# Stage two of a two-layer attention kernel as one unrolled sequence

### Which function is being tuned?

```python
x = x + L0_xattn(_layernorm(x), ctx)       # 4 batches, 256 rows of x, 1601 of ctx, 512 wide
x = x + L0_ffn(_layernorm(x))              # int4 weights, dequantised
x = x + L1_xattn(_layernorm(x), ctx)
x = x + L1_ffn(_layernorm(x))              # mixture of low-rank experts

def L0_xattn(Q, K):                        # 16 heads, latent width 32
    C_q, C_kv = Q @ Wq_d, K @ Wkv_d
    scores = einsum('bnhl,bkl->bhnk', (C_q @ W_qk).reshape(b, n, H, LKV), C_kv) / sqrt(LKV)
    attn = softmax(scores, axis=-1)
    return einsum('bhnk,bkhd->bnhd', attn, (C_kv @ Wv_u).reshape(b, nkv, H, HD))
def L0_ffn(x):                             # w = (weight_q - zero_point) * scale, groups of 128
    return einsum('bsi,oi->bso', x, w) + bias
```

### What was edited?

Stage one: buffers and loads of stage two's small inputs move into it. ScalarE issues them, and those of the int4 weights, behind its work on the first piece; the layer norm, the transposes and the latent queries of batch 0 are made there. Weight rows have four buffers in place of six, and the int4 weights are dequantised in place, from piece 3 on.

Stage two: the loop is unrolled. One generated order of all 16 groups (`course`) is followed by every engine. Whatever is neither score nor value step is an item of a ring over three PSUM banks. Value steps come in pairs, the probabilities have four buffers in place of two, and keys, values and x have two each. The work of `between` for batch e is put among the groups of batch e + 1; only the last batch has it behind (`after`). The first six maxima of each group stand before or behind the row of the group ahead of it. VectorE reads two ring items at each of three pauses within a layer norm.

```diff
+            def load_small():
+                act.dma_start(w0i[:, :, :], A["L0_ffn_weight_q"].rearrange("(a p) i -> p a i", p=P)).then_inc(w_0, 16)
...
+                act.dma_start(xa[:, :, :], A["x"][0].rearrange("(t p) d -> p t d", p=P)).then_inc(xa_in, 16)
+                act.dma_start(wqd[:, :, :], A["L0_xattn_Wq_d"].rearrange("(c p) n -> p c n", p=P)).then_inc(w_small, 16)
...
+                if n == 0:
+                    load_small()
...
-    NW = 6
+    NW = 4
...
-        pr = sb("pr", [P, 2, GC])
+        pr = sb("pr", [P, NPR, GC])
...
+    UNITS = [(0, 1), (2, 3), (4, 5), (6, 7), (8, 9), (10, 11), (12,)]
+    NPR = 4
+    LEAD = 6
...
+            extra, tail = {LEAD + 2: [("raise", s - 1)]} if s else {}, []
+            if g == 0 and e >= 0:
+                extra |= {20: [("xt", e, 0, 0)], 21: [("xt", e, 0, 1)], 23: [("a", b, 4)], 25: [("a", b, 5)],
+                          27: [("a", b, 6)], 29: [("a", b, 7)]}
+                tail = [("ffn", e, 0), ("ffn", e, 1)]
+            if g == 1 and e >= 0:
+                extra |= {18: [("xt", e, 1, 0)], 19: [("xt", e, 1, 1)], 23: [("q", e, 0)], 28: [("q", e, 1)]}
+                tail = [("q", e, 2)]
...
+        def before():
+            out = [("a", 0, 0), ("a", 0, 1)] + maxima(0, 0, 2)
+            for hp in range(2, 8):
+                out += [("a", 0, hp)] + maxima(0, 5 * hp - 8, 5 * hp - 3)
+            return out + [("row", 0)] + maxima(1, 0, LEAD)
...
+        def course(s):
+            main, row, tail = beside(s)
+            taken, given = [0], []
+            total = 2 * KT + 3 * (len(UNITS) - 2)
+
+            def some(share):
+                taken[0] += share
+                out = main[len(given):len(main) * taken[0] // total]
+                given.extend(out)
+                return out
+
+            for t in UNITS[0]:
+                yield "scores", s, t
+                yield from some(2)
+            for j, unit in enumerate(UNITS):
+                for t in UNITS[j + 1] if j + 1 < len(UNITS) else ():
+                    yield "scores", s, t
+                    yield from some(2)
+                for t in unit:
+                    yield "values", s, t
+                if j < len(UNITS) - 2:
+                    yield from some(3)
+                if j == len(UNITS) - 2:
+                    assert len(given) == len(main)
+                    yield from row
+            yield from tail
...
+            def ring_item(g):
+                n, out = at[g][0], bank_of(g)
+                if n >= RB:
+                    pe.wait_ge(*read(order[n - RB]))
```

More of the change, by code:

```diff
@@ L209, in groups @@
                 order += [g] + [("w", w) for w in ws[t:t + 1]]
+            if n == N - 3:
+                order += [("x", 0), ("x", 1)]
+            if n == N - 2:
+                order += [("cq",)]
             return order
@@ L293, in _ @@
             load(0)
-            for w in range(1, NW):
+            for w in range(1, F_Q):
                 load_w(w)
@@ L309, in _ @@
                     store_c(n - 1)
+                for w in weights_of(n + 1):
+                    load_w(w)
                 for t in range(TILES[p]):
@@ L340, in _ @@
                                           base=0, pattern=[[-1, P]], channel_multiplier=1))
+            ready.link(pool.memset(wvu[:, :, :, :], 0.0))
+            for h in range(2):
+                ready.link(pool.memset(wvu[64 * h + HD0:64 * h + HD0 + 1, :, h, HD0:HD0 + 1], 1.0))
             ready.link(pool.memset(xh[:, 1, :, XW - 1:XW].bitcast(F32), 0.0))
@@ L416, in turn_c, with turn_x, latent_queries @@
                 mm.then_inc(product, 1)
-            pe.wait_ge(const, 6)
+            def turn_x(half):
+                out = open_bank(("x", half))
+                pe.wait_ge(xa_done, 1)
+                for c in range(2):
+                    for t in range(TT):
+                        mm = pe.transpose(out[:, c * T + t * P:c * T + (t + 1) * P],
+                                          xa[:, t, (2 * half + c) * P:(2 * half + c + 1) * P], ident[:, :])
+                mm.then_inc(product, 1)
+            def latent_queries():
+                out = open_bank(("cq",))
+                pe.wait_ge(*read(("x", 1)))
+                pe.wait_ge(w_small, 16 * 9)
+                for c in range(DC):
+                    mm = pe.matmul(out[0:LQ, 0:T], wqd[:, c, :], xaT[:, c, :], start=(c == 0), stop=(c == DC - 1))
+                mm.then_inc(product, 1)
+            pe.wait_ge(const, 9)
             for n in range(N + 1):
@@ L571, in c_lo @@
                     .then_inc(done["dve"], 1)
[L573 to L591, removed]
@@ new lines, in _ @@
+            line = iter([(n, g) for n in range(N + 1) for g in groups(n)])
+            for n, g in line:
+                group(n, g)
+                if g == ("k", 2, 1):
+                    dve.wait_ge(xa_in, 16)
+                    layernorm(dve, Chain(dve, step_a, 0), xa, xa, ln["st"], ln["mv"], ln["v"], ln["t"], ln["u"], ln["y"],
+                              lambda: group(*next(line))).then_inc(xa_done, 1)
+                if n >= 3 and g[0] == "k" and g[2] == 2 and n <= 2 + DC:
+                    dequantise(n - 3)
@@ L670, in bank, with maxima @@
             return ps[:, i * BANK:i * BANK + n]
[L672 to L684, removed]
+        def maxima(s, first, end):
+            return [("max", s, i) for i in range(first, end)] if s < S else []
@@ new lines, in beside @@
+        def beside(s):
+            b, g = divmod(s, NG)
+            e, f = b - 1, b + 1
+            extra, tail = {LEAD + 2: [("raise", s - 1)]} if s else {}, []
[6 more added lines that the diff above has]
+                tail = [("q", e, 2)]
+            if g == 2 and e >= 0:
+                extra |= {12: [("q", e, 3)], 17: [("q", e, 4)]}
+                tail = [("q", e, 5)]
+            if g == 2 and f < B:
+                extra |= {20: [("xat", f, 0)], 21: [("xat", f, 1)], 24: [("cq", f)], 27: [("a", f, 0)], 30: [("a", f, 1)]}
+            if g == 3 and e >= 0:
+                extra |= {21: [("q", e, 6)], 27: [("q", e, 7)]}
+                tail = [("q", e, 8), ("q", e, 9)]
+            if g == 3 and f < B:
+                extra |= {12: [("a", f, 2)], 16: [("a", f, 3)]}
+            main, ahead = [], maxima(s + 2, 0, LEAD)
+            for i in range(LEAD, NI):
+                main += extra.get(i, []) + maxima(s + 1, i, i + 1)
+            if s + 1 == S:
+                return main, [], tail
+            return main, [("row", s + 1)] + ahead[:LEAD // 2], tail + ahead[LEAD // 2:]
@@ new lines, in items, with last_reader @@
+        def items():
+            yield from before()
+            for s in range(S):
+                yield from (w for w in course(s) if w[0] not in ("scores", "values"))
+            yield from after()
+        def last_reader(g):
+            if g[0] in ("xat", "cq") or g[0] == "q" and g[2] >= NQ or g[0] == "xt" and g[2:] == (0, 0):
+                return "act"
+            return "dve"
+        at, order, count = {}, [], {"act": 0, "dve": 0}
+        for g in items():
+            count[last_reader(g)] += g[0] != "row"
+            at[g] = (len(order), count[last_reader(g)])
+            order.append(g)
@@ L688, in latent_attention_and_ffn, with bank_of, turned, read @@
+        def bank_of(g):
+            return bank(M0 + at[g][0] % RB)
+        def turned(g):
+            return product, at[g][0] + 1
+        def read(g):
+            return (row_done, g[1] + 1) if g[0] == "row" else (done[last_reader(g)], at[g][1])
         qkv_slot = [u % 2 for u in range(NQ + NKL)] + [0] * TT
@@ new lines, in _ @@
+            load_rows(1, xa[:, :, :], xa_in)
+            load_keys(1)
+            load_rows(1, x[:, 1, :, :], x_in[1])
+            for b in range(1, B):
+                if b + 1 < B:
+                    sp.wait_ge(*turned(("xat", b, 1)))
+                    load_rows(b + 1, xa[:, :, :], xa_in)
+                    load_keys(b + 1)
+                store_x(b - 1)
+                if b + 1 < B:
+                    sp.wait_ge(x1_st, 16 * b)
+                    load_rows(b + 1, x[:, (b + 1) % 2, :, :], x_in[(b + 1) % 2])
+                store_qkv(b - 1)
@@ L841, in values, with scores @@
-            def values(e, g, kt):
-                n = g * KT + kt
-                if kt == 0:
-                    pe.wait_ge(o_done, ONE + e * NG + g)
-                if n == 0:
-                    pe.wait_ge(cv_in, ONE + (e + 1) * 32)
-                pe.wait_ge(exp_done, ONE + e * NG * KT + n + 1)
-                for half in range(2):
-                    mm = pe.matmul(bank(OB)[64 * half:64 * half + 64, :], cv[0:keys[kt], kt, :],
-                                   pr[0:keys[kt], n % 2, half * BANK:(half + 1) * BANK],
+            def scores(s, kt):
+                n, (b, g) = s * KT + kt, divmod(s, NG)
+                if kt == 0:
+                    pe.wait_ge(row_done, s + 1)
+                if kt == 0 and s == 0:
```

(211 more changed lines are left out.)

610 lines of the change are left out of this document (199 added, 411 removed).

### What did one profiled run look like?

The page is one execution under the profiler, slowest core; times in us unless marked ns, Lnnn a source line. Parts: engine busy times, 40 slices in busy tenths (PEclk is TensorE's granted clock), DMA queues, the critical chain, the costliest instruction groups (busy, mean ns, idle before and its releaser), DMA issues. The chain is left out here.

```text
span 2157.4 us, 25080 instructions
## 1 busy us (share of the span) xinstructions
PE 1956.8 (91%) x8690; PEld 1366.7 (63%) x8690; DVE 1132.7 (53%) x2097; ACT 941.3 (44%) x1614; POOL 650.4 (30%) x504
## 2 busy tenths in 40 slices
PE   7999959988996997899669999999999999999986
PEld 7999944437444743743536777766776777766762
DVE  2434316645654664564355666665556566564413
ACT  2323212441451344145126566655666466665550
POOL 0000000000000000000017676665666566765650
PEclk9999976998997998899769999999999999999985
DMA  5457640002000200200161222212322222211112
GB/s 177 156 176 240 182 105 1 1 16 76 27 0 25 93 0 15 76 18 1 59 175 42 71 67 71 58 42 68 81 71 71 51 80 71 55 48 53 30 30 92
DMA packets 109692, 149.38 MB, mean 69 GB/s; under 512 B 28777, under 2 KB 87529, under 8 KB 106510
## 3 DMA queue, kind: packets, MB, share of 16 engines
q1 hardware_dynamic: 101326, 143.79, 23.2%
q10 hardware_dynamic: 8256, 4.22, 0.8%
HBM read 96.52 MB, written 51.39 MB: 69 GB/s over the span
## 5 line engine op out<-in xcount | busy, mean ns | idle before, releaser
L1405 POOL TENSOR_TENSOR pl<-pf,ph 128x512 fp32r<-128x512 f32 (+1 forms) x480 | 639.9, 1352 | 349.9 <-ACT pf L1572 348.0
L1568 ACT ACTIVATE ph<-ps 128x512 fp32r<-128x512 f32 (+1 forms) x480 | 287.4, 599 | 350.4 <-PE ps L1476 349.7
L1631 DVE TENSOR_REDUCE pm<-ps 128x1 f32<-128x464 f32 (+1 forms) x512 | 321.1, 637 | 156.7 <-PE ps L1422 148.1
L1103 DVE TENSOR_REDUCE pm<-ps 128x1 f32<-128x400 f32 (+1 forms) x512 | 268.9, 569 | 140.4 <-PE ps L816 136.9
L1020 ACT ACTIVATE pr<-ps 128x1024 f32<-128x1024 f32 (+1 forms) x208 | 211.3, 1023 | 211.1 <-PE ps L834 210.7
L1572 ACT ACTIVATE pf<-ps 128x512 f32<-128x512 f32 (+1 forms) x480 | 287.2, 598 | 2.4 <-POOL pl L1405 2.1
L1394 POOL MEMSET vf<- 128x96 f32 x1 | 0.2, 183 | 788.0 <-POOLq L612 788.0
L849 PE MATMUL ps<-pr,cv 128*64 128x512 f32 (+1 forms) x832 | 226.3, 619 | 7.6 <-ACT pr L1020 7.5
L1422 PE MATMUL ps<-kh,qh 96*128 96x464 f32 (+1 forms) x512 | 203.4, 404 | 20.7 <-DMA ql<-q_scr 12.6
L1494 PE MATMUL ps<-pl,vh 128*97 128x512 f32 (+1 forms) x480 | 195.1, 406 | 20.8 <-POOL pl L1405 19.7
L1491 PE MATMUL ps<-ph,vh 128*97 128x512 f32 (+1 forms) x480 | 195.7, 408 | 4.8 <-ACT ph L1568 4.8
(11 more groups left out here) (215 smaller groups left out, 2662.0 us busy)
## 6 DMA issues: line engine op xcount, KB each, us to landing
woT<-wo_turned SPq DMA_DIRECT2D x16, 1536.0 KB, 8.8
cnat<-in_ctx_dram SPq DMA_DIRECT2D x16, 768.0 KB
q_scr<-qst SPq DMA_DIRECT2D x48, 256.0 KB, 2.3
kf<-k_scr SPq DMA_DIRECT2D x16, 696.4 KB, 4.9
vf<-v_scr SPq DMA_DIRECT2D x16, 672.0 KB
v_scr<-vst SPq DMA_DIRECT2D x64, 144.0 KB, 1.9
k_scr<-kst SPq DMA_DIRECT2D x36, 192.0 KB, 5.4
wo_turned<-wo_out SPq DMA_DIRECT2D x32, 192.0 KB, 3.1
```

Of the source, the lines that this page charges most:

```text
L1103: dve.reduce_max(pm[:, j, ch:ch + 1], bank(at)[:, 0:k], AX).then_inc(mx_done, 1)
L1405: pool.tensor_tensor(pl[0:m, n % 2, cols], pf[0:m, half, :], ph[0:m, n % 2, cols].bitcast(F32), ALU.subtract).then_inc(plo, 1)
L1568: act.activation(ph[0:keys[kt], n % 2, cols], src, ACT.Exp, scale=S1).then_inc(phi, 1)
L1631: ins = dve.reduce_max(pm[:, j, ch:ch + 1], at[:, 0:cuts[ch][1]], AX)
```

### How long did it take before?

| | before |
|---|---|
| time, median of 3 runs | 2154.68 us (2154.64 to 2156.42) |
| profiled execution, time / span | 2159.22 us / 2157.4 us |
| PE busy | 1956.8 us (91%) |
| DVE busy | 1132.7 us (53%) |
| ACT busy | 941.3 us (44%) |
| POOL busy | 650.4 us (30%) |

### Faster or slower?

The edit saved 1.7% of the run time.

| | before | after |
|---|---|---|
| time, median | 2155.55 us (2154.64 to 2161.72, 4 runs) | 2119.77 us (2117.03 to 2121.88, 4 runs) |
| ratio to before | | 0.9827, 95% interval 0.9805 to 0.9849 |
| span of the profiled execution | 2157.4 us | 2120.1 us |
| PE busy | 1956.8 us | 1953.8 us |

A forecast was written before the change was run, and what follows sets the result against it. The prediction took TensorE to bound stage two. Savings of 20 + 3 + 45 + 12 + 12 us, less 12 us for norms, made 80 us, so 2075 us, with a range of 2035 to 2115 us.

The forecast's parts named there:

- the price of the layer norm inside the sequence: Among stage two's groups: VectorE skips ring reads about 3 us per norm, three banks cover half; eleven norms cost 12 us.
- The passages: Three stretches between batches in stage two, PE idle 58 us together: spreading their work fills some 45 us of idle time.
- Value steps in pairs: Stage two's 208 tiles: each change from score to value products seems to cost 0.1 us; pairing saves 12 us.
- The clock term: Passages between batches, clock granted at 0.83 to 0.85: a clock that stays at full speed saves 12 us.
- The start of stage two: PE waits 20.14 us there for small loads and the first layer norm; making these in stage one saves 20 us.
- the stage-one term: First loads: the int4 weights no longer compete with them, saving about 3 us.
- the end of stage two and the later stages: Behind the last batch: the last passage stays as it is; the sum has no term for it or later stages.

### Why the gain was 36 us and not 80

**The main cause of the gain was named rightly.** The kernel gained because the work between two batches (norm, feed-forward product, norm, projections), during which PE had waited 18.6 to 19.8 us per passage, now stands among the groups of the next batch. With that work put back into one block and all else of the change kept, the kernel took 2150.7 us, against 2119.8 us with it spread and 2155.2 us before. PE's idle time between the first row of maxima and the last values was 70.7 us with the work in one block and 40.7 us with it spread.

**The step that failed most is the price of the layer norm inside the sequence.** The forecast gave eleven norms 12 us together, from the time in which three banks run full, and elsewhere assumed a clock that stays at full speed. Only nine stand in it. With the arithmetic of these nine left out the kernel took 2089.8 us, 30 us less; between the first row of maxima and the last values 29 us went, of which 12 us were idle time of PE and 18 us busy time. The wait itself was sized nearly rightly, 1.3 us a norm against 1.1; that the total of 12 us fits is in part luck, as the count was too high. What was missed is that PE then works more slowly: from 481 to 489 us, right after a gap of 0.97 us, it was granted 0.60 of its clock, and a pair of value steps took 3.68 us and not 1.94. Whether VectorE's time or the clock is what must be won back stays open: with the norm kept and VectorE reading the ring at ten places in it and not at three, the clock cost PE about 19 us in place of 30 (by the estimate given below), and the kernel still took 2118.3 us.

**The passages.** 45 us of idle time were to be filled. Idle time in the middle part (first row of maxima to last values) fell by 25.7 us, and two new waits are already in that: the norms' (11.7 us), and about 1 us a group in which PE waits for VectorE to spread the row of maxima (13.4 us in 15 waits; 1.4 us of such matmul waits before). Added back, they make it 49 us. Some 6 us of this are not the passages' (PE waited 7.5 us for probabilities before, 1.3 us after), which leaves about 43. So the passages were filled as forecast, but the new order has waits of its own, and the second of them was not foreseen.

**Value steps in pairs, and the clock.** 12 us were expected from each. The clock term had the wrong sign: the mean granted clock over the middle part rose only from 0.94 to 0.95, and what a clock below full speed cost PE while it worked, estimated from the granted clock and the busy time of stretches of 2 us, went from about 22 to 30 us; it was 16 us with the norms' arithmetic left out. PE's busy time in the middle part fell by 9.4 us in all, and would have fallen by 27.7 us without that arithmetic (609.6 us before, 581.9 us with it left out). By the same estimate the work at full clock fell by 17 us. A plain group takes 28.41 us in place of 29.04, which is 10 us in 16 groups, if all of it is laid to the pairs; evener maxima are in it too, and no run parts them.

The middle part was put at 57 us in all and gave 35.4 us: 26 us of idle time and 17 us of work, less 8 us of clock.

**The start of stage two.** 20 us were expected, 15.9 us came. The wait of 20.14 us is gone, but PE waits 5.07 us at the new start, so 15 us of it are won. The transposes and first products moved into stage one took 6.9 us here (310.72 to 317.63 us). Against that, the queries and the 32 first maxima, now taken in turns through three banks, take 38.4 us where they took 32.4; their granted clock is still 0.56 (0.50 before). The forecast put this part at no change.

**Stage one.** The forecast had 3 us won; 11.4 us were lost. It counted what the moved loads transfer and never what it takes ScalarE to issue them. Eight loads held it for 13 us, and with them the copy that frees a bank for PE. Issued by SyncE instead, they let stage two begin at 298.3 us in place of 307.0, and the kernel took 2113.0 us. The 2.6 us that stay fit the products moved into the stage, but single traces differ by as much. The Trainium skill, page "DMA: Bandwidth & Descriptors", section "Issuing engines are not separate DMA queues", says that starting a transfer on another engine saves only the issue time, "which is usually small relative to the DMA itself". Here it is not small: the four issues for 16 KB each of wvu took 5.50 us, 1.4 us apiece, where 2.3 us passed from issue to landing.

In sum: the stage-one term is off by 14 us, the start by 4, the norms with the clock and the passages by 22, and the end of stage two and the later stages, counted as nothing, by 3. That is the difference between 80 and 37 us of span.

### What carries over to other kernels?

Work that fills an idle stretch of the bounding engine brings its own small waits along; price them with the clock they cost, not only with their length, by reading the granted clock and the length of like matmuls right behind a gap in the old trace. When reads of a shared ring and a long dependent chain share one engine, ask whether that engine has time left in that stretch at all: spreading the reads finer helped the clock there, but not the time. And before a load is moved into the program of a busy engine, look up what its issue took in the old trace, not only its bytes, allow for more in the new place (the eight loads took 6.9 us to issue in the old trace and 13.2 us in the new), and see which copy stands behind it.

### What was not expected of the hardware?

- Three loads of wqk, 128 KB each, took ScalarE 7.08 us to issue in the middle of stage one; at the start of stage two the same three took 3.75 us in the kernel before. Four loads of 16 KB took 5.50 us and 2.59 us. The issue of the same transfer was about twice as long in stage one. Other transfers ran in both places (253 GB/s from 38 to 52 us, 202 GB/s from 296 to 300 us), and no run shows what made the difference.
- A gap of 0.97 us in PE's work was followed by a stretch of 8 us at a mean granted clock of 0.60. An equal one at 411.9 us, in batch 0, was not (1.00 from 412 to 420 us). So a gap of this length may or may not bring the clock down, and no run here shows what decides it.
- Around the feed-forward product the clock was 0.57 from 513 to 517 us, right behind a wait of 0.94 us for the row of maxima; its 16 matmul records took 8.83 us, no less than the 8.87 us in the passage before the change.
